# Expert numbers loaded singly and carried between passes, passes of 24 tiles, and a third accumulator in a mixture-of-experts stage

## The edit

A pass is 24 tiles, so there are 6; the split of the next layer's weights keeps its 12 pieces, two in a pass. There are three accumulators, with six buffers for results in place of four; the third is filled with zeros, loaded and summed like the second. TensorE's sequencer loads each expert number by itself, without the range check and three tiles ahead, behind the gate and up products; three registers carry the numbers from one pass to the next. In attention, some tiles lie at another place in SBUF.

```diff
-BODY = 12
+BODY = 24
-ACCS = 2
+ACCS = 3
...
-                        rows = k.d_acc[1][bass.ds(i * GTOK + P, GTOK)]
-                        sp.dma_start(rows.rearrange("(p r) h -> p (r h)", r=GROUP), zeros).then_inc(filled, 16)
+                        for c in range(1, ACCS):
+                            rows = k.d_acc[c][bass.ds(i * GTOK + P, GTOK)]
+                            sp.dma_start(rows.rearrange("(p r) h -> p (r h)", r=GROUP), zeros).then_inc(filled, 16)
...
-    RING, YRING = LOADS_AHEAD, 4
+    RING, YRING = LOADS_AHEAD, 2 * ACCS
+    PREPS = 2
...
-                    if s == 0:
-                        prep.load(sp, i)
+                    if s % (BODY // PREPS) == 0:
+                        prep.load(sp, i * PREPS + s // (BODY // PREPS))
...
-            def load_experts(first, count):
-                row = k.expert[0:1, bass.ds(first, count)]
-                return nc.values_load_multi_w_load_instructions(row, engines=[mybir.EngineType.PE],
-                                                                min_val=0, max_val=E - 1)[1]
+            def load_expert(n):
+                return nc.values_load(k.expert[0:1, bass.ds(n, 1)], engines=[mybir.EngineType.PE], min_val=0,
+                                      max_val=E - 1, skip_runtime_bounds_check_because=
+                                      "it counts which of 16 experts begin at or in front of a slot, less one")
...
-            begin = load_experts(0, 2)
+            AHEAD = 3
+            kept = [nc.alloc_registers(f"expert{c}", engines=[mybir.EngineType.PE]) for c in range(AHEAD)]
+            begin = [load_expert(c) for c in range(AHEAD)]
...
+            for c in range(AHEAD):
+                nc.regs_mov(kept[c], begin[c])
             with pe.Fori(0, ITERS) as i:
-                experts = list(load_experts(i * BODY, 2))
+                experts = [nc.snap(r, min_val=0, max_val=E - 1) for r in kept]
                 for s in range(BODY):
                     n = i * BODY + s
-                    experts += load_experts(n + 2, 1)
                     turn_x(n + 3, (s + 3) % RING, arrival(i, s + 3), (s + 3) % 2)
                     gate_up(n + 2, s % 2, experts[s + 2])
+                    experts.append(load_expert(n + AHEAD))
                     turn_hidden(n + 1, (s + 1) % 2)
                     multiply_down(n, s % 2, experts[s])
+                for c in range(AHEAD):
+                    nc.regs_mov(kept[c], experts[BODY + c])
...
-                    if s == BODY // 2:
-                        prep.split(pool, i)
+                    if s % (BODY // PREPS) == BODY // PREPS // 2:
+                        prep.split(pool, i * PREPS + s // (BODY // PREPS))
...
-        free = FF_BLOCKS * H
+        free = 0
...
-        settled, added = (there(1, F32, 2 * AU, H) for _ in range(2))
+        settled, *added = (there(c % 2, F32, 2 * AU, H) for c in (1, 1, 0))
...
-                for c, out in enumerate((settled, added)):
+                for c, out in enumerate((settled, *added)):
...
-                nc.vector.tensor_tensor(settled[:, mine, :], settled[:, mine, :], added[:, mine, :], ALU.add)\
+                nc.vector.tensor_tensor(settled[:, mine, :], settled[:, mine, :], added[0][:, mine, :], ALU.add)\
+                    .then_inc(pre_vec.sem, 1)
+                wait(dve, pre_vec, j, f"part{half}")
+                nc.vector.tensor_tensor(settled[:, mine, :], settled[:, mine, :], added[1][:, mine, :], ALU.add)\
                     .then_inc(pre_vec.sem, 1)
```

More of the change, by code:

```diff
@@ L237, in _ @@
                                 .then_inc(filled, 16)
-                        rows = k.d_acc[1][bass.ds(i * GTOK + P, GTOK)]
-                        sp.dma_start(rows.rearrange("(p r) h -> p (r h)", r=GROUP), zeros).then_inc(filled, 16)
-            sp.wait_ge(filled, 16 * (LOADS_AHEAD + ACCS + GROUPS * (FILLS + 1)))
+                        for c in range(1, ACCS):
+                            rows = k.d_acc[c][bass.ds(i * GTOK + P, GTOK)]
+                            sp.dma_start(rows.rearrange("(p r) h -> p (r h)", r=GROUP), zeros).then_inc(filled, 16)
+            sp.wait_ge(filled, 16 * (LOADS_AHEAD + ACCS + GROUPS * (FILLS + ACCS - 1)))
         @block.gpsimd
@@ L1209, in expert_stage @@
                                     "h_hi", "h_lo", "down_done", "y_done", "masked", "weighed"))
-        prep = Layer1Split(nc, ctx, k, ITERS)
+        prep = Layer1Split(nc, ctx, k, PREPS * ITERS)
         block = ctx.enter_context(nc.Block())
@@ L1540, in attention_stage @@
         rstd = sb("rstd", [P, 2 * AU])
-        settled, added = (there(1, F32, 2 * AU, H) for _ in range(2))
+        settled, *added = (there(c % 2, F32, 2 * AU, H) for c in (1, 1, 0))
         pre_st, pre_mv = sb("pre_st", [P, 2 * AU, 6]), sb("pre_mv", [P, 2 * AU, 2])
         pre_std, pre_rstd, pre_shift = (sb("pre_" + n, [P, 2 * AU]) for n in ("std", "rstd", "shift"))
-        pre_vec = Steps(sem("settle_vector_steps"), ["sum0", "stats0", "sum1", "stats1", "mv", "rstd", "shift"])
+        pre_vec = Steps(sem("settle_vector_steps"), ["part0", "sum0", "stats0", "part1", "sum1", "stats1", "mv", "rstd", "shift"])
         pre_sca = Steps(sem("settle_scalar_steps"), ["std", "out"])
@@ L1923, in settle_sum @@
             def settle_sum(j, half):
-                dve.wait_ge(pre_loaded, j * 32 + 32)
+                dve.wait_ge(pre_loaded, (j + 1) * 16 * ACCS)
                 mine = slice(half * AU, (half + 1) * AU)
-                nc.vector.tensor_tensor(settled[:, mine, :], settled[:, mine, :], added[:, mine, :], ALU.add)\
+                nc.vector.tensor_tensor(settled[:, mine, :], settled[:, mine, :], added[0][:, mine, :], ALU.add)\
+                    .then_inc(pre_vec.sem, 1)
+                wait(dve, pre_vec, j, f"part{half}")
+                nc.vector.tensor_tensor(settled[:, mine, :], settled[:, mine, :], added[1][:, mine, :], ALU.add)\
                     .then_inc(pre_vec.sem, 1)
```

## What the kernel has to compute

```python
comb = zeros((N, E)).at[arange(N)[:, None], top_idx].add(top_vals)   # E = 16, K = 4
g = einsum('nh,ehi->eni', h, w_gate)                                  # 256 -> 176
u = einsum('nh,ehi->eni', h, w_up)
y = einsum('eni,eih->enh', silu(g) * u, w_down)
routed = einsum('enh,ne->nh', y, comb)
...
x = layernorm(x + routed + sg * shared)
```

## The kernel as it stood

| | before |
|---|---|
| median of three runs | 1770.79 us |
| profiled execution | 1771.3 us, span 1769.5 us |
| mean granted TensorE clock | 0.909 of full |
| PE busy | 1430.8 us (81%) |
| DVE busy | 1111.3 us (63%) |
| ACT busy | 774.1 us (44%) |
| POOL busy | 846.4 us (48%) |
| indirect additions (L1319) | 144, from 608.7 to 975.1 us, 1555 ns each on POOL |

### Its profile

One profiled execution on the slowest core, in us unless ns is written; L12 is line 12 of the kernel. 1 busy time (PEld: TensorE's weight loads), 2 busy tenths in 40 slices (PEclk: granted clock), 3 DMA queues, 4 the chain that ended last, 5 costly groups with the idle time before them and its releaser, 6 DMA issues. The chain is left out here.

```text
span 1769.5 us, 36812 instructions
## 1 busy us (share of the span) xinstructions
PE 1430.8 (81%) x10449; PEld 931.2 (53%) x10451; DVE 1111.3 (63%) x2614; ACT 774.1 (44%) x1562; POOL 846.4 (48%) x742
## 2 busy tenths in 40 slices
PE   4775753459999898989898269798898996999997
PEld 2332322347777566666666145455555653566664
DVE  5989883765565465656555366767667574454554
ACT  5465552324444344444444244544454452343443
POOL 2554542435565466666667236667576673000000
PEclk9787885579999999999999589999899997999999
DMA  8455351012322466767666410010000000000000
GB/s 249 120 160 152 123 192 43 0 50 104 109 105 98 124 118 114 119 118 120 119 115 108 151 48 1 3 48 1 1 2 2 1 1 1 1 25 12 12 24 24
DMA packets 94797, 129.17 MB, mean 73 GB/s; under 512 B 10496, under 2 KB 78336, under 8 KB 94336
## 3 DMA queue, kind: packets, MB, share of 16 engines
q1 hardware_dynamic: 67840, 90.29, 17.0%
q0 software_dynamic: 26880, 37.83, 12.3%
HBM read 55.23 MB, written 72.85 MB: 72 GB/s over the span
## 5 line engine op out<-in xcount | busy, mean ns | idle before, releaser
L1643 POOL TENSOR_TENSOR moe_lo<-moe_lo,moe_hi 128x512 f32<-128x512 f32 x192 | 249.3, 1315 | 171.8 <-ACT moe_lo L1838 170.3
L1319 POOL DMA_INDIRECT acc<-ex_y,ex_token x144 | 223.9, 1555 | 132.1 <-DVE ex_y L1399 70.4
L1838 ACT ACTIVATE moe_lo<-ps 128x512 f32<-128x512 f32 x192 | 114.3, 597 | 163.0 <-PE ps L1754 161.2
L1889 DVE TENSOR_REDUCE at_top<-ps 128x2 f32<-128x512 f32 (+1 forms) x204 | 130.4, 680 | 68.2 <-PE ps L1708 66.3
L996 POOL DMA_INDIRECT slots<-sh_rows,sh_slot x128 | 124.5, 972 | 95.0 <-DVE sh_slot L1122 63.2
L1344 ACT ACTIVATE ex_sil<-ps 128x176 f32<-128x176 f32 x146 | 46.4, 318 | 213.6 <-PE ps L115 207.4
L1749 PE MATMUL ps<-at_q,moe_hi 128*128 128x512 f16 x384 | 117.5, 388 | 19.8 <-ACT moe_lo L1838 11.5
L113 PE MATMUL ps<-tm_xhi,l_hi 128*128 128x512 f16 x192 | 80.1, 417 | 65.2 <-POOL tm_xlo L258 60.3
L2080 POOL COPY ff_xc<-x 128x1024 f32 x9 | 10.3, 1141 | 219.4 <-PE ps L2093 210.2
L1386 DVE SCALAR_TENSOR_TENSOR ex_hid<-ex_sil,ex_weight,ps 128x176 f32<-128x176 f32 x146 | 57.9, 397 | 90.9 <-ACT ex_sil L1344 84.2
L113 PE MATMUL ps<-ff_xhi,l_hi 128*128 128x512 f16 x256 | 98.0, 383 | 2.4 <-DVE ff_xlo L2174 2.4
(11 more groups left out here) (301 smaller groups left out, 4430.6 us busy)
## 6 DMA issues: line engine op xcount, KB each, us to landing
ex_rows<-slots SPq DMA_DIRECT2D x150, 144.5 KB
slots<-x SPq DMA_DIRECT2D x72, 289.0 KB, 4.5
tm_wraw<-in_moe SPq DMA_DIRECT2D x64, 186.0 KB, 2.4
moe_lo<-acc SPq DMA_DIRECT2D x8, 1024.0 KB, 7.0
acc<-x SPq DMA_DIRECT2D x34, 128.0 KB, 7.4
acc<-x SPq DMA_DIRECT2D x8, 512.0 KB, 5.3
out<-x SPq DMA_DIRECT2D x8, 512.0 KB, 2.9
x<-in_x SPq DMA_DIRECT2D x4, 896.0 KB, 11.3
```

The costliest lines, as they stand in the source:

```text
L1319: nc.gpsimd.indirect_dma_start(k.d_acc[s % ACCS], bass.IndirectOffsetOnAxis(token[:, s:s + 1], 0), y[:, s % YRING, :], None, compute_op=AL ...
L1643: nc.gpsimd.tensor_tensor(pr[:, v % RING_P, :], ex[:, v % RING_E, :], bias[:, g, t - kt, :, :].rearrange("p r n -> p (r n)"), ALU.mult)\
L1838: nc.scalar.activation(ex[:, v % RING_E, :], ps[:, 3 + v % 2, :], ACT.Exp, scale=SCALE)\
L1889: nc.vector.tensor_reduce(top[:, t, g, r0:r0 + heads], ps[:, 1 + u % 2, :].rearrange("p (r n) -> p r n", r=heads), AX_X, ALU.max).then_inc ...
```

## Timing with the edit

Faster: a run takes 2.3% less time than it did.

The kernel after took 1728.82 us (median of four runs, 1727.4 to 1730.95) against 1771.55 us for the kernel before on the same chip: ratio 0.9765, 95% interval 0.975 to 0.9779, so 42.7 us less. The forecast was 1743 us, 28 us less.

The account below looks back on a forecast made before the run. The prediction took TensorE as the expert stage's spine, with GpSimd's floor just under its pace. From 1770.8 us it took off 39 us in the stage and added 11 us in attention: 1743 us, range 1722 to 1763.

Parts of the forecast that it names:

- Gaps between tiles: Expert stage, TensorE between tiles: half to two thirds of the 0.22 us gap goes, 0.13 us a tile, 19 us.
- Pass ends: Expert stage: six of the 12 pass ends go, at 2.9 us each, 17 us.
- the loads at the others: Expert stage, remaining pass ends: each loses two expert-number loads, about 0.5 us, 3 us together.
- the fallen clock: TensorE after a pass end: slower matmuls for some three microseconds, estimated at about 1.3 us lost.
- Sum of the stage: Expert stage: savings from tile gaps, removed pass ends and fewer loads at the remaining ones, together 39 us.
- The third accumulator: GpSimd's additions in the expert stage: 2.46 us apart would bind 2.19 us tiles with two accumulators, not with three.
- Given back in attention: Attention: sums over the accumulators done twice, 1.22 us per half, plus a third transfer; 11 us lost.
- The terms up to the loop: Attention's start: first group's sums 2.4 us, third transfer about 3 us, second group perhaps 3 us, all lost.
- the sums inside the loop: Attention's loop: second sums of the later six groups, with VectorE half idle, cost about 3 us in all.
- The other side of the forecast: Whole kernel: load waits still starve TensorE, pass ends cost double, 11 us of extras remain; 1781 us, slower 0.06.

## Looking back

### Why the prediction was right in direction and short in size

The main cause of the measured 42.7 us is that TensorE lost the range check on the expert numbers' loads (0.23 us of each of 144 tiles), and a third accumulator let the additions follow. Neither is enough alone: TensorE's gaps and the chain of additions over two accumulators held the kernel before to nearly the same pace. With the range check put back, and nothing else, the kernel took 1761.4 us, 32.5 us more than the kernel after. With two accumulators in place of three, and nothing else, it took 1770.0 us, as long as the kernel before.

- **Gaps between tiles, mis-sized.** The prediction let half to two thirds of a gap of 0.22 us go, 0.13 us a tile or 19 us, because the load's new place behind the products would cover it. The check alone was worth 0.23 us a tile: the stage from the first to the last addition went from 304.5 to 337.4 us with it, although it stood behind the products. For a load without the check the place did nothing: moved back ahead of the rows' turning, the kernel took 1723.6 us. What helped was the check's instructions gone from TensorE's queue, not queued products to hide them behind. What the place does for a checked load was not run by itself.
- **Pass ends, a price that held for the old loads only.** The prediction took 2.9 us a pass end, so 17 us for six, and 3 us more for the loads at the others. For the kernel before that is near: over a pass end a tile started 4.18 us after the one before it and the next 3.06 us later (means), against 2.32 us for others, so a pass end cost 2.6 us. The price wasn't one of the pass end as such. With the old loads and three accumulators, going from 12 to 24 tiles a pass saved 7.2 us, 1.2 us a pass end; with the new loads it is 1.9 us in all, inside the runs' spread. The 1.84 us of idle time at a pass end belonged to the old loads: with the new ones it is 0.28 to 0.33 us even in passes of 12 (0.45 us at one of eleven). Carrying the numbers and loading them singly and behind the products, still checked, was worth 17.4 us, of which the traces place 1.4 us at each pass end and the rest within the passes. So the new loads, and not longer passes, took the pass ends' cost away. Part of the 1.3 us that the prediction gave to the fallen clock was real in the kernel before: two of its passes with a fall took 30.88 and 30.80 us, the next, without, 30.03 us, about 0.8 us.
- **Sum of the stage.** The terms were to make 39 us; the stage fell by 61.9 us between its first and last addition, 22.9 us more. Attention gave back 7.9 us more than forecast, so part of the miss cancelled, and that was luck.
- **The third accumulator, right.** It was to bind at two and not at three. In the kernel before, both limits stood close together: the third accumulator alone took the stage from 366.4 to 364.2 us, and the new loads with long passes but two accumulators left it at 366.8 us. In that last kernel VectorE waited 95.3 us in 80 waits for additions to land, between 610 and 890 us. It cost more than the chain of 4.6 us for two tiles, since the delay of each weight split on GpSimd stayed, and stopped TensorE too, 3.08 us in one such stop.
- **Given back in attention, 11 us forecast, 18.9 us in the traces.** The terms up to the loop came out: 2.9 us until the first sum, 2.5 us for the two sums of the first group, 3.0 us for the second group, 8.4 us together against 8.4 forecast. The step that failed was the sums inside the loop, 3 us for six later groups. Groups have 1024 tokens and not 512, so only two are left for the loop, and its turns with them grew by 6.9 and 5.2 us (113.6 to 120.5 and 114.1 to 119.4 us); in the turn after them 1.6 us came back. VectorE being idle for much of the loop was no room: its sums stand ahead of the maxima that TensorE waits for.

The last point is seen in the timeline of the loop. DVE after, then what PE waited for, after and at the same place before:

```profile
1024.45 1.49 DVE L1934 TENSOR_TENSOR moe_lo<-moe_lo 128x1024 f32<-128x1024 f32 x1
1025.98 2.17 DVE L1937 TENSOR_TENSOR moe_lo<-moe_lo,moe_hi 128x1024 f32<-128x1024 f32 x1
1028.07 1.27 DVE L1897 TENSOR_REDUCE at_top<-ps 128x2 f32<-128x512 f32 x2
```

```profile
1028.80 0.40 PE L1713 MATMUL ps<-at_cst 128*128 128x256 bf16 x1 [3.06 <-DVE at_top L1897]
1028.99 0.63 PE L1716 MATMUL ps<-moe_hi,at_q 128*128 128x256 f16 x2
```

```profile
1082.04 0.28 PE L1705 MATMUL ps<-at_cst 128*128 128x256 bf16 x1 [0.85 <-DVE at_top L1889]
1082.16 0.38 PE L1708 MATMUL ps<-moe_hi,at_q 128*128 128x256 f16 x2
```

PE idles 3.06 us at the place where it idled 0.85 us before: the second sum's 2.17 us goes straight through. With four such sums in the two turns of the loop, 8.8 us of the 12.1 us are explained if each costs what this one does. The rest wasn't isolated; part of it can be the clock, since behind the longer wait the matmuls show 0.63 us in place of 0.38 us, and the first of the two turns has a granted clock of 0.94 against 0.97.

The other side of the forecast, 1781 us with nothing gained in the stage, didn't come. The kernel with the old loads, three accumulators and passes of 24 took 1778.7 us, which is nearly that number by another sum: its stage is 11.5 us shorter than before, and its attention 20.3 us longer.

### What to carry to other kernels

Idle time of TensorE put down to "issue" near work that uses a register can be the price of its queue's own instructions, as it was here: count checks and loads there first, and drop or carry them before moving them or unrolling further. When one limit goes, run the next one alone: here the new loads with two accumulators gained nothing, the third accumulator by itself lost 16.5 us, and only the two together paid. A profile's releaser is a guess where several semaphores are waited for: look how long the named work had been done. Price work added to an engine by what stands behind it in its queue, not by the engine's idle share.

### What the runs showed of the hardware

- A checked load of one expert number cost TensorE 0.23 us a tile more than an unchecked one, although it stood behind six products of another tile.
- POOL's indirect addition shows 1.55 us, but it landed 3.8 us after its issue (median in the kernel before; 3.6 to 6.0 us in the kernel after with two accumulators). Additions that waited for the one before on the same accumulator started 4.4 us or more behind it, 4.7 us by the median in the kernel before. The Trainium skill, "Perfetto Trace Analysis", section "DMA Instruction — SWDGE (GPSIMD)", says that the end shown is when the last descriptor is written and not when the data has moved; the trace agrees.
- The second sum of VectorE took 1.22 us where GpSimd stood idle (at 931.03 us) and 2.17 us in the loop (at 1025.98 us), where GpSimd was at work on a run of products (from 1023.59 us, 5.67 us long):

```profile
1023.59 5.67 POOL L1651 TENSOR_TENSOR moe_lo<-moe_lo,moe_hi 128x512 f32<-128x512 f32 x3 [2.59 <-ACT moe_lo L1846]
```

  The Trainium skill, "Trainium Architecture — The Big Picture", section "What this means for kernel authors", says that of the engines only VectorE and GpSimd contend for SBUF, through a shared port with an exclusive lock. The two durations fit that; no run here took GpSimd's work away to show it.
